# A fused attention and adapter kernel: new order of TensorE work before, around and after its loop over batches

**Profile.** One profiled execution on the slowest core, in us unless ns is written; L12 is line 12 of the kernel. 1 busy time (PEld: TensorE's weight loads), 2 busy tenths in 40 slices (PEclk: granted clock), 3 DMA queues, 4 the chain that ended last, 5 costly groups with the idle time before them and its releaser, 6 DMA issues.

```text
span 146.8 us, 5986 instructions
## 1 busy us (share of the span) xinstructions
PE 134.0 (91%) x2560; PEld 96.4 (66%) x2560; DVE 117.8 (80%) x185; ACT 107.8 (73%) x187; POOL 58.3 (40%) x71
## 2 busy tenths in 40 slices
PE   6999869559989999999999999999999999999890
PEld 3574758434867678676867586848775787657760
DVE  1439997992879977998799879989899977977643
ACT  4297699737887798888889698969986988554310
POOL 7924125400656505570449024920583056524000
PEclk9999999999999999999999999999999999999999
DMA  4822262058406760486037801881079200920303
GB/s 103 336 98 66 90 142 40 4 119 256 133 0 181 197 185 0 143 210 199 2 94 193 253 14 20 231 249 56 2 205 256 59 2 20 259 96 4 143 0 143
DMA packets 7757, 17.64 MB, mean 120 GB/s; under 512 B 1208, under 2 KB 2104, under 8 KB 7744
## 3 DMA queue, kind: packets, MB, share of 16 engines
q1 hardware_dynamic: 7312, 16.42, 39.6%
q10 hardware_dynamic: 432, 1.05, 1.8%
HBM read 9.05 MB, written 4.22 MB: 90 GB/s over the span
## 4 chain that ended last, share of the span: by engine, by line
PE 83%; DVE 7%; issue 4%; ACT 3%; DVEq 0%; ACTq 0%
PE ps_att L406 18%; PE ps_proj L339 17%; PE ps_att L383 11%; PE ps_scores L356 10%; PE ps_att L398 5%; PE ps_scores L367 5%; PE ps_adapter L461 5%; PE ps_adapter L472 4%; PE ps_proj L294 2%; PE ps_att L428 2%; DVE key_q L805 2%; PE ps_att L306 1%; DVE att L854 1%; DVE keyT L798 1%; DVE val L822 1%
## 5 line engine op out<-in xcount | busy, mean ns | idle before, releaser
L736 POOL TENSOR_TENSOR key_q<-keyT,bit_mask 128x512 f32<-128x512 f32 x28 | 29.0, 1058 | 52.9 <-DVE keyT L798 52.9
L617 ACT ACTIVATE key_k<-keyT 32x512 f32<-32x512 f32 x60 | 37.7, 628 | 3.8 <-DVE keyT L798 3.2
L339 PE MATMUL ps_proj<-w_k,xT 128*128 128x256 f32 x128 | 30.9, 385 | 0.8 <-ACT ps_proj L572 0.6
L406 PE MATMUL ps_att<-attT,w_o 128*128 128x512 f32 x56 | 25.8, 604 | 1.4 <-ACT attT L625 0.7
L339 PEld LDWEIGHTS ps_proj<-w_k,xT 128*128 128x128 f32 x128 | 23.1, 190 | 4.4 <-issue 1.3
L586 ACT ACTIVATE probsT<-ps_scores,bit_mask 128x512 f32<-128x512 f32 x32 | 19.2, 679 | 1.6 <-PE ps_scores L367 1.5
L406 PEld LDWEIGHTS ps_att<-attT,w_o 128*128 128x128 f32 x56 | 10.1, 189 | 13.9 <-issue 10.2
L356 PE MATMUL ps_scores<-key_k,key_q 128*32 128x64 f32 x1024 | 16.7, 219 | 1.6 <-issue 1.6
L356 PEld LDWEIGHTS ps_scores<-key_k,key_q 128*32 128x32 f32 x1024 | 15.2, 108 | 3.9 <-issue 3.5
L383 PEld LDWEIGHTS ps_att<-val_k,probsT 128*32 128x32 f32 x1024 | 15.1, 108 | 3.6 <-issue 3.5
L383 PE MATMUL ps_att<-val_k,probsT 128*32 128x64 f32 x1024 | 16.7, 218 | 0.6 <-issue 0.6
(11 more groups left out here) (88 smaller groups left out, 180.4 us busy)
## 6 DMA issues: line engine op xcount, KB each, us to landing
xT<-in_x SPq DMA_DIRECT2D x8, 512.0 KB, 3.4
val_k<-val SPq DMA_DIRECT2D x32, 128.0 KB, 2.4
out<-out_sb SPq DMA_DIRECT2D x16, 256.0 KB, 2.5
row_bc<-batch_rows SPq DMA_DIRECT2D x8, 320.0 KB, 4.6
key_row_bc<-batch_rows SPq DMA_DIRECT2D x6, 128.0 KB, 4.4
adapter_sb<-in_adapter ACTq DMA_DIRECT2D x1, 513.0 KB, 4.1
wT<-in_wT ACTq DMA_DIRECT2D x2, 256.0 KB, 4.8
style_sb<-in_style SPq DMA_DIRECT2D x1, 262.0 KB, 3.9
```

The source lines that it names most:

```text
L339: last = nc.tensor.matmul(ps_proj[:, b, u * F:(u + 1) * F], xT[:, k, t * P:(t + 1) * P], w_k[:, k, :], start=False, stop=(k == KC - 1), sk ...
L406: last = nc.tensor.matmul(ps_att[:, m, :], w_o[:, k, m * P:(m + 1) * P], attT[:, k, :], start=(k == 0), stop=(k == KC - 1))
L617: last = nc.scalar.activation(key_k[part, b, a], keyT[part, b], ACT.Copy)
L736: last = nc.gpsimd.tensor_tensor(key_q[:, b, :, u, :].rearrange("p r (x l) -> p x r l", l=PAIRS), keyT[:, b], bit_mask[:, u:u + 1].unsquee ...
```

**Starting point.**

| what | us |
|---|---|
| time, median of 3 runs (lowest to highest) | 149.61 (148.54 to 151.76) |
| the profiled execution: its own time, its span | 149.32, 146.8 |
| TensorE busy | 134.0 (91%) |
| VectorE busy | 117.8 (80%) |
| ScalarE busy | 107.8 (73%) |
| GpSimd busy | 58.3 (40%) |
| TensorE busy in the window 62 to 78 | 15.84 of 16.00 |
| VectorE busy in the window 62 to 78 | 14.71 of 16.00 |

**Computes.**

```python
B, N, F, H, D = 8, 512, 256, 16, 16

def modulated_linear(x, s, aff_w, aff_b, w, b):       # weights differ per batch
    style = s @ aff_w.T + aff_b
    w_mod = w[None, :, :] * style[:, None, :]
    demod = rsqrt(sum(w_mod * w_mod, axis=2) + 1e-8)
    return einsum('bni,boi->bno', x, w_mod * demod[:, :, None]) + b

# attention among the 16 heads of one token; queries = keys = values
kx = modulated_linear(x, s, k_...).reshape(B, N, H, D)
A = softmax(einsum('bnhd,bnjd->bnhj', kx, kx) / sqrt(D), axis=-1)
att = einsum('bnhj,bnjd->bnhd', A, kx).reshape(B, N, F)
x1 = x + modulated_linear(att, s, o_...)
# adapter with per-batch weights, hidden width 64
out = x1 + x1 + relu(x1 @ (down * dg + db)) @ (up * ug + ub)
```

**Modification.** Before the loop, `attend(0)` now stands ahead of `project(1, 1)`, and the transposes of the attention of batch 0 stand between the two score tiles of batch 1. VectorE therefore makes the second tile of keys of batch 1 behind the attention tokens of batch 0, and copies two parts of the key spread of batch 1 where it copied one (ScalarE two instead of three). ScalarE moves the adapter part of the condition rows behind the exponentials of batch 0 and the residual input of batch 1 behind its first spread of keys.

The output projection is split into a first half per bank (weights block 0, both banks) and a second half per bank (weights block 1). The first half now ends the loop's turn, and also stands before the loop for batch 0; the turn begins with the second half.

Behind the loop, the probabilities of batch 7 are transposed between the two second halves, `attend` of batch 7 stands ahead of `adapter_down(6)` and waits for the residual bank by bank, the transposes and output projections of batch 7 alternate, with four projection pieces in four separate PSUM places, and VectorE does the second residual of batch 6 behind the first sum of `row_sums`.

```diff
@@ tensor
-            def scores(e):
-                for b in range(NB):
+            def scores(e, tiles=range(NB)):
+                for b in tiles:
...
             def attend(e):
                 pe.wait_ge(val_k_placed, after(e, 16 * NA, 16 * NA))
-                if e >= 1:
+                by_bank = not isinstance(e, Batch) and e == B - 1
+                if e >= 1 and not by_bank:
                     pe.wait_ge(x1_ready, after(e + -1, 2, 2))
                 for half in range(2):
                     pe.wait_ge(probsT_ready, after(e, 2, half + 1))
                     for u in range(NU):
+                        if by_bank and half == 0:
+                            pe.wait_ge(x1_ready, after(e - 1, 2, u + 1))
...
-            def output_projection(e):
+            def output_projection_begin(e):
                 pe.wait_ge(wo_ready, after(e, 1, 1))
-                pe.wait_ge(attT_ready, after(e, 2, 2))
-                for k in range(KC):
-                    for m in range(KC):
-                        last = nc.tensor.matmul(ps_att[:, m, :], w_o[:, k, m * P:(m + 1) * P], attT[:, k, :],
-                                                start=(k == 0), stop=(k == KC - 1))
-                        if k == KC - 1:
-                            last.then_inc(oproj_mm, 1)
+                for m in range(KC):
+                    pe.wait_ge(attT_ready, after(e, 2, m + 1))
+                    nc.tensor.matmul(ps_att[:, m, :], w_o[:, 0, m * P:(m + 1) * P], attT[:, 0, :], start=True, stop=False)
+
+            def output_projection_end(m):
+                nc.tensor.matmul(ps_att[:, m, :], w_o[:, 1, m * P:(m + 1) * P], attT[:, 1, :],
+                                 start=False, stop=True).then_inc(oproj_mm, 1)
...
-            def last_output_projection(e, u):
+            def last_output_projection(e, u, m):
                 pe.wait_ge(wo_ready, after(e, 1, 1))
                 pe.wait_ge(attT_ready, after(e, 2, u + 1))
-                for m in range(KC):
-                    for k in range(KC):
-                        last = nc.tensor.matmul(ps_att[:, u, m * TOK:(m + 1) * TOK], ...
+                if u == 1 and m == 1:
+                    pe.wait_ge(out_ready, after(e - 1, 2, OUT_FIRST + 2))
+                for k in range(KC):
+                    last = nc.tensor.matmul(ps_last[u][m], ...
                 last.then_inc(oproj_mm, 1)
...
             def step(e):
-                output_projection(e + -1)
+                for m in range(KC):
+                    output_projection_end(m)
                 transpose_probs(e)
                 project(e + 1, 0)
                 attend(e)
...
                 adapter_up(e + -1)
                 scores(e + 1)
+                output_projection_begin(e)
 
             scores(0)
             project(1, 0)
             transpose_probs(0)
+            attend(0)
             project(1, 1)
-            attend(0)
-            scores(1)
+            scores(1, [0])
             transpose_att(0)
+            scores(1, [1])
+            output_projection_begin(0)
             with pe.Fori(0, B - 2) as count:
                 step(Batch(count, 1))
-            output_projection(B - 2)
+            output_projection_end(0)
             transpose_probs(B - 1)
+            output_projection_end(1)
+            attend(B - 1)
             adapter_down(B - 2)
-            attend(B - 1)
+            last_transpose_att(B - 1, 0)
             adapter_up(B - 2)
-            for u in range(NU):
-                last_transpose_att(B - 1, u)
-            for u in range(NU):
-                last_output_projection(B - 1, u)
+            last_output_projection(B - 1, 0, 0)
+            last_transpose_att(B - 1, 1)
+            last_output_projection(B - 1, 0, 1)
+            for m in range(KC):
+                last_output_projection(B - 1, 1, m)
@@ scalar
-            condition_rows()
+            key_condition_rows()
             exponentials(0, 0)
+            exponentials(0, 1)
             output_demodulation()
-            exponentials(0, 1)
-            residual_input(1)
+            adapter_condition_rows()
             place_probs(0, 0)
             place_probs(0, 1)
             spread_keys(1, 0)          # two parts in batch 1, three before
+            residual_input(1)
             spread_keys(1, 1)
...
             place_probs(B - 1, 1)
+            output_weights(B - 1)
             hidden(B - 2)
-            output_weights(B - 1)
@@ vector
             keys(1, 0)
-            last_key_copy(1, 0)
+            last_key_copies(1, 0)      # two parts of 32 partitions each, one before
             row_sums(0)
-            keys(1, 1)
-            last_key_copy(1, 1)
             for u in range(NU):
                 attention_tokens(0, u)
+            keys(1, 1)
             normalise(0)
+            last_key_copies(1, 1)
             values(1)
             key_weights(2)
...
-            residual(B - 2)
-            row_sums(B - 1)
+            residual(B - 2, [0])
+            row_sums(B - 1, lambda: residual(B - 2, [1]))
```

More of the change, by code:

```diff
@@ L138, in build @@
         ps_att = pb("ps_att", 2, N)
+        ps_last = [[ps_att[:, 0, 0:TOK], ps_att[:, 0, TOK:N]], [ps_att[:, 1, 0:TOK], ps_adapter[:, 1, 0:TOK]]]
         ps_up = [ps[:, :, 0:TOK].rearrange("p b (m n) -> p b m n", m=KC) for ps in (ps_adapter, ps_proj)]
@@ L420, in last_transpose_att @@
                 last.then_inc(attT_mm, 1)
-            def last_output_projection(e, u):
+            def last_output_projection(e, u, m):
                 pe.wait_ge(wo_ready, after(e, 1, 1))
                 pe.wait_ge(attT_ready, after(e, 2, u + 1))
-                for m in range(KC):
-                    for k in range(KC):
-                        last = nc.tensor.matmul(ps_att[:, u, m * TOK:(m + 1) * TOK], w_o[:, k, m * P:(m + 1) * P],
-                                                attT_by_u[:, u, k, :], start=(k == 0), stop=(k == KC - 1))
+                if u == 1 and m == 1:
+                    pe.wait_ge(out_ready, after(e - 1, 2, OUT_FIRST + 2))
+                for k in range(KC):
+                    last = nc.tensor.matmul(ps_last[u][m], w_o[:, k, m * P:(m + 1) * P],
+                                            attT_by_u[:, u, k, :], start=(k == 0), stop=(k == KC - 1))
                 last.then_inc(oproj_mm, 1)
@@ L545, in key_row, with key_condition_rows @@
                                      scale=-0.5).then_inc(key_row_ready, 1)
-            def condition_rows():
+            def key_condition_rows():
                 act.wait_ge(cond_mm, 1)
@@ L551, in condition_rows, with adapter_condition_rows @@
                                      bias=eps_bias[0:B, 0:1]).then_inc(rows_log, 1)
-                nc.scalar.activation(rows[0:B, DG:UG], ps_adapter[0:B, 1, DG:UG], ACT.Copy).then_inc(rows_ready, 1)
                 act.wait_ge(rows_log, 1)
                 nc.scalar.activation(rows[0:B, 0:F], rows[0:B, 0:F], ACT.Exp, scale=-0.5).then_inc(rows_ready, 1)
+            def adapter_condition_rows():
+                nc.scalar.activation(rows[0:B, DG:UG], ps_adapter[0:B, 1, DG:UG], ACT.Copy).then_inc(rows_ready, 1)
                 act.wait_ge(cond_mm, 2)
@@ L614, in spread_keys @@
                     act.wait_ge(scores_mm, after(e - 1, 2, 2))
-                for a in range(NA if e >= 2 else 3):
+                for a in range(NA if e >= 2 else 3 - e):
                     part = slice(a * 32, (a + 1) * 32)
@@ L808, in queries, with last_key_copies @@
                 last.then_inc(key_q_ready, 1)
-            def last_key_copy(e, b):
+            def last_key_copies(e, b):
                 dve.wait_ge(keyT_ready, after(e, 2, b + 1))
                 dve.wait_ge(scores_mm, after(e - 1, 2, 2))
-                part = slice((NA - 1) * 32, NA * 32)
-                nc.vector.tensor_copy(key_k[part, b, NA - 1], keyT[part, b]).then_inc(last_key_ready, 1)
+                for a in range(2, NA):
+                    part = slice(a * 32, (a + 1) * 32)
+                    last = nc.vector.tensor_copy(key_k[part, b, a], keyT[part, b])
+                last.then_inc(last_key_ready, 1)
             def values(e):
@@ L835, in softmax_shift, with row_sums @@
                                         ALU.subtract).then_inc(shifted, 1)
-            def row_sums(e):
+            def row_sums(e, between=None):
                 dve.wait_ge(exps_ready, after(e, 2, 2))
@@ L842, in row_sums @@
                                         AX.X, ALU.add).then_inc(sums_ready, 1)
+                if between:
+                    between()
                 dve.wait_ge(sums_ready, after(e, 1, 1))
@@ L868, in normalise, with residual @@
                                             inv.to_broadcast([P, TILES, D // KC, H]), ALU.mult).then_inc(att_n_ready, 1)
-            def residual(e):
+            def residual(e, chunks=range(KC)):
                 dve.wait_ge(xb_ready, after(e, 1, 1))
@@ L877, in residual @@
```

(6 more changed lines are left out.)

**Estimate beforehand.** The prediction took the loop to be bound by TensorE, busy 15.84 of 16.00 us. Loop -1.3, head +0.7 and tail -0.5 summed to -1.1 us, giving 148.5 us, range 146.7 to 150.2.

**After the run.** Change in run time: +2.8%.

The changed kernel took 153.31 us (median of 4 runs, 152.19 to 153.86) against 150.03 us for the kernel before beside it: a ratio of 1.0279, 95% interval 1.0233 to 1.0326. Run once more, unaltered, with the last experiment it took 153.0 against 150.36 us, ratio 1.0177 (1.0080 to 1.0273). It is slower, by some 2 to 3%; the second interval alone reaches down to 0.8%. Each ratio is formed from the fast executions of both kernels, so it can differ a little from the quotient of the two medians beside it.

A forecast was written before the change was run, and what follows sets the result against it.

The forecast's parts named there:

- Mechanism ahead of the loop: Before the loop: later second key tile of batch 1 delays values, their placement, then x of batch 2; 0.7 us lost.
- Its size: Before the loop: values of batch 1 end at 31.9 instead of 29.6 us, attend(1) about 0.7 us later.
- The loop: Each turn's opening: projection's first half behind the scores needs only the first attention copy; net about 0.2 us a turn.
- six openings: Openings of turns with the split output projection, about 0.2 us gained at each, 1.3 us in all.
- The bubble: TensorE's wait at a turn's opening: 0.3 to 0.4 us taken away, 0.15 us or so lost again to softmax.
- The tail: Behind the loop: attend of batch 7 skips the adapter matmul's wait, last residual overlaps its projection; about 0.5 us saved.
- The idle time ahead of the loop: Idle stretches of issue before the loop were to be gone, with attend(1) still ending about 0.7 us later.
- The other outcome: Late x and values hold the first turn 4 us or more, loop returns nothing: 152.7 us; over 2% slower, chance 0.05.

The follow-up runs named there:

- the last experiment: The changed kernel with only the second key projection of batch 1 and its keys put back to their earlier place: 149.64 against 150.36 us, ratio 0.9990 (0.9938 to 1.0041).

**Why the prediction was wrong.**

The prediction was 148.5 us (146.7 to 150.2), with "faster by over 2%" at 0.17 and "slower by over 2%" at 0.05; the time was 153.31 us. Its sum was -1.3 us in the loop, +0.7 us ahead of it, -0.5 us behind it. The main cause of the slowdown is the stretch ahead of the loop. The second tile of keys of batch 1, moved behind attend of batch 0, made both the softmax of batch 1 (1.5 us) and, through the values and SyncE's queue, the x of batch 2 late (TensorE waited 2.1 us for it). With the new order there alone, on the kernel before, the time was 1.0396 (1.0291 to 1.0502) of before, and with that order alone put back in the changed kernel it was 0.9859 (0.9806 to 0.9912). With only the second key projection and its keys put back it was 0.9990 (0.9938 to 1.0041), and the head 2.7 of 3.6 us shorter.

- **Mechanism ahead of the loop: right for x, but incomplete.** The prediction said that moving the second key projection of batch 1 behind attend delays its keys, then the values, then their placement, and, as SyncE issues in order, the load of x of batch 2 behind it. That is the chain in the trace: x's first reader starts 25.27 us after the first score matmul instead of 20.37, and TensorE idles 2.14 us for it. With x loaded ahead of the placement the ratio was 1.0083 instead of 1.0279, and the stretch up to the end of attend of batch 1 (the head) 28.55 instead of 30.08 us; another 1.6 us of the difference between these two profiles lie ahead of the first score matmul, where this load plays no part. In the trace of the changed kernel x is issued 0.1 us behind the last placement, which ends at 38.71, although its buffer had been free since the projection and the residual input of batch 1 ended near 29.9. What the prediction left out is the softmax of batch 1: its second score tile waits for the same late keys, and the transposes of its probabilities start at 22.25 instead of 20.80 us. With x loaded early, this is what TensorE waited for instead.
- **Its size: wrong, and this is the step that failed.** "Attend(1) ends about 0.7 us later" was 3.6 us (30.08 against 26.47 us from the first score matmul). The values were forecast to end at 31.9 us, which is 16.3 us behind the first score matmul, and ended at 17.97. The keys came when forecast (28.5 us; 28.6 on the clock of the profile before). Between them and the end of the values the forecast left 3.4 us, which fits the durations of before: 1.34 us for the normalisation, about 0.85 for two key copies and 1.31 for the values. But in the new order the first two coincide with GpSimd's masking of the queries and took 2.10 and 1.59 us. With GpSimd held back until they were done they took 1.26 and 0.85 us, the values ended at 16.41, close to the date forecast, and the ratio was 1.0079 (1.0020 to 1.0137). To this came 0.4 us of slower issue of the placements (3.01 us for 2.60) and 0.5 us of slower landing of x (4.13 for 3.6); no run shows their cause, and in a second profile of the same kernel the placements took 2.43 us. Together x came 2.8 us later than forecast, and attend(1) ended 2.9 us later than forecast. The error was that a duration was taken from a row of the old order without asking what runs beside it in the new one.
- **The loop: right in sign, half in size.** About 0.2 us a turn was forecast, 0.11 us measured (15.42 to 15.31), so 0.6 us over five turns where 1.3 was in the sum for six openings (six times 0.2 is 1.2). The bubble was mis-sized: 0.3 to 0.4 us were to be taken away, and the transposes could start only 0.20 us sooner (5.62 instead of 5.82 us behind the start of the scores). The softmax took back 0.09 us of that, less than the 0.15 allowed. The sixth opening lies ahead of the loop; with the old order put back there, that stretch was 0.9 us shorter than before, of which about 0.7 us came of shorter idle time that the profile puts down to nothing.
- **The tail: right in size, half right in its reasons.** 0.5 us was forecast and measured (22.58 to 22.06 us from the last scores to the end). All of it is there when attend of batch 7 ends (9.25 instead of 9.78 us); the overlap of the last residual with its projection, the other reason named, gave nothing more, as 12.8 us follow in both kernels. Loop, tail and the split projection ahead of the loop together are worth 1.4%: with the old order ahead of the loop the kernel took 147.98 against 149.99 us.
- **What the sum did not hold.** In the profiled pair another 2.1 us lie ahead of the first score matmul, where the order of work is the same in both kernels. It is the eight matmuls of the key row sums, 3.78 us after and 1.99 us before, and what follows from them. Without them the pair differs by 2.5 us, or 1.7%. They were slow in both profiles of the changed kernel, in that with the old order ahead of the loop and in that with GpSimd held, but fast in the changed kernel with x loaded first and in that with the second key projection put back, whose instructions are the same up to there. The profiles of the two slow variants are of the longest execution of each (149.97 us of 146.82 to 149.97, and 151.99 of 149.33 to 151.99). This speaks for something that differs between executions and against the change, but it isn't settled: both profiles of the unaltered changed kernel had it, and neither of the two profiles with the loop of before.
- **The idle time ahead of the loop.** The prediction counted on the holes of issue there to vanish. They stayed or moved: 0.59 us stood ahead of the second part of the first score tile in the changed kernel; with x early, attend of batch 1 stopped for 1.21 us, and with only the projection back the first score tile of batch 1 for 2.18 us, for nothing that the profile names. No run here isolates them.
- **The other outcome.** The sentence on it named late transfers that hold the first turn by 4 us or more and a loop that returns nothing, with 152.7 us. Its own terms give more: 149.6 us and 4 less 0.5 for the tail are 153.1. The stretch ahead of the loop did lose 3.6 us, but the loop and the tail returned 1.1 us in the profile, so the closeness to 153.31 is in part luck: in the profile the slow key row sums made up for what the loop and the tail returned; slower by over 2% was given a chance of only 0.05.

**What to carry to other kernels.**

When a step is moved later, follow its product into every queue that issues in program order: a load standing behind a transfer that waits for the product is late by the same amount, though it needs nothing of it. Price each moved VectorE operation by what GpSimd does at its new time, not by its row in the old order; here the overlap cost 1.6 us in two small operations, and holding GpSimd back shortened the head by 2 us although it delayed its own result. A hole on TensorE of two microseconds can be paid twice, once as idle time and, in some executions, again at the halved clock.

**What the runs showed of the hardware.**

VectorE's normalisation (two inputs in SBUF) and its key copies (SBUF to SBUF) and GpSimd's multiplication slow each other. In the changed kernel one piece of the normalisation took 0.65 us and the other 1.53, one copy 1.17 us and the other 0.42, and the two GpSimd operations 2.85 us together; with GpSimd held back until VectorE was done, these were 1.26 us for both pieces, 0.85 for both copies and 2.04. A transpose that reads PSUM did not suffer (changed kernel, later in the same timeline):

```profile
50.60 1.28 DVE L841 STREAM_TRANSPOSE val<-ps_proj 128x512 f32<-128x512 f32 x2
...
50.75 2.04 POOL L753 TENSOR_TENSOR key_q<-keyT,bit_mask 128x512 f32<-128x512 f32 x2 [2.38 <-DVE keyT L815]
```

The Trainium skill (GPSIMD Engine Reference, Key points) says that GpSimd shares its SBUF interfaces with VectorE, in contention with VectorE instructions that are in a two-port mode or have two SBUF inputs; the normalisation, which has two SBUF inputs, agrees with its 2.10 instead of 1.26 us, and so do the transposes that read PSUM, with 1.28 us for two beside GpSimd and 1.31 us without it. The key copies have one SBUF input, and no row shows whether they run in a two-port mode; they slowed all the same, 1.59 instead of 0.85 us.

The eight matmuls of 128x256 near the start took 1.99 us in four of the eight profiles and about twice that in the other four (the kernel before, then the changed kernel):

```profile
5.85 1.99 PE L306 MATMUL ps_att<-w_sq,style_sq 128*128 128x256 f32 x8 [0.16 <-DVE style_sq L759]
```

```profile
6.37 3.78 PE L307 MATMUL ps_att<-w_sq,style_sq 128*128 128x256 f32 x8
```

The granted clock reads 1.00 in those windows, so the records of the clock do not show this slowness. In the middle of the kernel they did: 0.50 after idle stretches of 1.16 to 2.40 us, in some profiles and not in others (TensorE idled 2.14 us for x in the first profile of the changed kernel and kept 1.00).
